# Attention with a tree feed-forward: a slot of two pairs of heads, half-array products together, shared score banks

## What was changed

A slot now carries two pairs of heads (a quad): 128 slots instead of 256. In each slot TensorE first makes the scores of both pairs, then the attended values of the quad three slots back, and after these only full-array products. Both heads' banks are doubled for scores (`ps_s[pair % 2][head]`), the separate banks of transposed probabilities are gone, and the transposes write into the score banks once the scores in them have been masked. The buffers of probabilities go from 4 to 8 pairs, those of minima, totals and inverses from 2 to 4. The values of all rows go through `ps_x`, with one of the four products in slot 3 of the row before; leaf weights go through `ps_o`. All projection weights are transposed and split ahead of the first slot. The other engines' orders follow.

```diff
-    E_LAG, I_LAG, T_LAG, K_LAG, V_LAG, O_LAG = 1, 2, 3, 4, 5, 7
+    QUADS = PAIRS // 2
+    SLOTS = BATCH * QUADS
+    T_LAG, V_LAG, O_LAG = 2, 3, 4
+    LAST = SLOTS + O_LAG
+    PBUF, TBUF, LBUF = 8, 4, 4
...
-        ps_s = [bank("ps_s0"), bank("ps_s1")]
-        ps_p = [bank("ps_p0"), bank("ps_p1")]
+        ps_s = [[bank(f"ps_s{j}{h}") for h in range(2)] for j in range(2)]
...
# TensorE, scores(p): p is a pair, i = p % 2
+                wait(pe, qk_kept, p + 1, turn, PLOOP)
                 for h in range(2):
+                    wait(pe, pt_kept[h], p - 2 * (T_LAG + 1) + 1, turn, PLOOP)
...
-                        last = nc.tensor.matmul(ps_s[h][:, lo:hi], qk[i][d, 0, t * P:(t + 1) * P],
+                        last = nc.tensor.matmul(ps_s[i][h][:, lo:hi], qk[i][d, 0, t * P:(t + 1) * P],
...
# TensorE, transpose_probabilities(p)
+                wait(pe, p_scaled, p + 1, turn, PLOOP)
                 for h in range(2):
+                    wait(pe, low_made[h], min(p + 2 * T_LAG + 1, 2 * SLOTS), turn, PLOOP)
                     for n in range(BLOCKS // P):
+                        last = nc.tensor.transpose(ps_s[p % 2][h][:, n * P:(n + 1) * P],
+                                                   p_sb[p % PBUF][:, h, n * P:(n + 1) * P], ident[:])
...
# TensorE, the slot
+            def slot(q, turn):
+                b, n = q // QUADS, q % QUADS
+                if is_quad(q):
+                    scores(2 * q, turn)
+                    scores(2 * q + 1, turn)
+                if is_quad(q - V_LAG):
+                    attend(q - V_LAG, turn)
+                if n == 0 and is_row(b - 2):
+                    transpose_out(b - 2, turn)
+                if is_quad(q + 1):
+                    project(2 * q + 2, turn)
+                if is_quad(q - T_LAG):
+                    transpose_probabilities(2 * (q - T_LAG), turn)
+                    transpose_probabilities(2 * (q - T_LAG) + 1, turn)
+                if q == 0:
+                    make_lw()
+                    values(0, 0, None)
+                if n < 3 and is_row(b):
+                    values(b, n + 1, turn)
+                if n == 3 and 0 < b + 1 < BATCH:
+                    values(b + 1, 0, turn)
+                if is_quad(q + 1):
+                    project(2 * q + 3, turn)
+                if n == 3 and is_row(b - 1):
+                    leaves_out(b - 1, turn)
+                if is_quad(q - O_LAG):
+                    project_out(q - O_LAG, turn)
+                if n == 0 and is_row(b - 1):
+                    transpose_leaves(b - 1, turn)
                 if n == 1 and is_row(b):
                     gate_logits(b, turn)
                 if n == 2 and is_row(b + 1):
                     transpose_x(b + 1, turn)
...
# ScalarE, the slot
+                if n == 1 and is_row(b - 1):
+                    round_leaves(b - 1, turn)
+                if n == 2 and is_row(b):
+                    gates(b, turn)
+                if is_quad(q - 1):
+                    exponentials(2 * q - 1, 1, turn)
+                if is_quad(q):
+                    exponentials(2 * q, 0, turn)
+                if is_quad(q - V_LAG):
+                    round_attended(q - V_LAG, turn)
+                if is_quad(q):
+                    exponentials(2 * q, 1, turn)
+                if is_quad(q + 1):
+                    keep_projected(2 * q + 2, turn)
+                if is_quad(q - T_LAG):
+                    keep_transposed(2 * (q - T_LAG), turn)
+                    keep_transposed(2 * (q - T_LAG) + 1, turn)
+                if is_quad(q):
+                    exponentials(2 * q + 1, 0, turn)
+                if is_quad(q + 1):
+                    keep_projected(2 * q + 3, turn)
```

More of the change, by code:

```diff
@@ L213, in run, with is_quad @@
         def run(eng, slot):
-            for g in range(FIRST, START):
-                slot(g, None)
+            for q in range(FIRST, START):
+                slot(q, None)
             with eng.Fori(0, TURNS) as turn:
[L218 to L224, removed]
+                for q in range(START, START + LOOP):
+                    slot(q, turn)
+            for q in range(END, LAST + 1):
+                slot(q, None)
+        def is_quad(q):
+            return 0 <= q < SLOTS
         def is_row(b):
@@ L315, in make_lw @@
                 pe.wait_ge(loaded_leaves, 2 * 16)
-                pe.wait_ge(tanh_made, 1)
                 for c in range(LC):
-                    last = nc.tensor.matmul(ps_x[:, c * DM:(c + 1) * DM], lvt[:, c * P:(c + 1) * P], wot[:],
+                    last = nc.tensor.matmul(ps_o[:, c * DM:(c + 1) * DM], lvt[:, c * P:(c + 1) * P], wot[:],
                                             start=True, stop=True)
                 last.then_inc(lw_made, 1)
-            def transpose_probabilities(g, turn):
-                wait(pe, p_scaled, g + 1, turn, LOOP)
-                for h in range(2):
[L327 to L331, removed]
@@ L333, in scores @@
-            def scores(g, turn):
-                wait(pe, qk_kept, g + 1, turn, LOOP)
-                i = g % 2
+            def scores(p, turn):
+                i = p % 2
+                wait(pe, qk_kept, p + 1, turn, PLOOP)
+                if p == 1:
+                    pe.wait_ge(wqk_split, 4)
+                for h in range(2):
+                    wait(pe, pt_kept[h], p - 2 * (T_LAG + 1) + 1, turn, PLOOP)
                 for t, (lo, hi) in enumerate(((0, P), (P, BLOCKS))):
                     for h in range(2):
-                        if t == 0:
-                            wait(pe, low_made[h], g, turn, LOOP)
@@ L340, in scores @@
                         d = slice(h * DH, (h + 1) * DH)
-                        last = nc.tensor.matmul(ps_s[h][:, lo:hi], qk[i][d, 0, t * P:(t + 1) * P],
+                        last = nc.tensor.matmul(ps_s[i][h][:, lo:hi], qk[i][d, 0, t * P:(t + 1) * P],
                                                 qk[i][d, 1, 0:hi - lo], start=True, stop=True)
[L343 to L347, removed]
+                last.then_inc(s_done, 1)
@@ new lines, in transpose_probabilities @@
+            def transpose_probabilities(p, turn):
+                wait(pe, p_scaled, p + 1, turn, PLOOP)
+                for h in range(2):
+                    wait(pe, low_made[h], min(p + 2 * T_LAG + 1, 2 * SLOTS), turn, PLOOP)
+                    for n in range(BLOCKS // P):
+                        last = nc.tensor.transpose(ps_s[p % 2][h][:, n * P:(n + 1) * P],
+                                                   p_sb[p % PBUF][:, h, n * P:(n + 1) * P], ident[:])
+                    last.then_inc(pt_done[h], 1)
@@ L348, in project @@
+            def project(p, turn):
+                b, n = p // PAIRS, p % PAIRS
                 if n == 0:
@@ L351, in project @@
                     pe.wait_ge(wqk_split, 2 * (n // WP + 1))
-                wait(pe, qk_kept, g, turn, LOOP)
+                wait(pe, qk_kept, p, turn, PLOOP)
                 for side in range(2):
@@ L358, in project, with attend @@
                 last.then_inc(qk_done, 1)
-            def attend(g, turn):
-                b, n = g // PAIRS, g % PAIRS
+            def attend(q, turn):
+                b, n = q // QUADS, 2 * (q % QUADS)
                 if n == 0:
                     wait(pe, v_kept, VQ * (b + 1), turn, 2 * VQ)
+                if q == 0:
+                    pe.wait_ge(lw_kept, 1)
                 for h in range(2):
-                    wait(pe, pt_kept[h], g + 2, turn, LOOP)
-                wait(pe, at_split, g // 2, turn, LOOP // 2)
+                    wait(pe, pt_kept[h], 2 * q + 2, turn, PLOOP)
+                wait(pe, at_split, q, turn, LOOP)
                 for j in range(2):
-                    for k, (lo, hi, q) in enumerate(((0, 2 * P, 0), (2 * P, 3 * P, P))):
+                    for k, (lo, hi, c) in enumerate(((0, 2 * P, 0), (2 * P, 3 * P, P))):
                         for h in range(2):
                             col = (2 * (n + j) + h) * DH
-                            last = nc.tensor.matmul(ps_o[h * DH:(h + 1) * DH, j * SEQ + q:(j + 1) * SEQ],
+                            last = nc.tensor.matmul(ps_o[h * DH:(h + 1) * DH, j * SEQ + c:(j + 1) * SEQ],
                                                     v_sb[b % 2][:, k, col:col + DH],
-                                                    pt_sb[(g + j) % PBUF][:, h, lo:hi],
+                                                    pt_sb[(2 * q + j) % TBUF][:, h, lo:hi],
                                                     start=(j == 0 and k == 0), stop=(k == 1),
@@ L378, in attend, with project_out @@
                 last.then_inc(pv_done, 1)
[L380 to L384, removed]
+            def project_out(q, turn):
+                b, n, i = q // QUADS, 2 * (q % QUADS), q % 2
+                wait(pe, at_rounded, q + 1, turn, LOOP)
+                wait(pe, at_split, q + 1, turn, LOOP)
+                if q == 0:
                     pe.wait_ge(wo_split, 1)
@@ L407, in gate_logits @@
```

(165 more changed lines are left out.)

152 lines of the change are left out of this document (56 added, 96 removed).

## The computation

```python
# x: [32, 256, 128]; 16 heads of 64; 255 router nodes, 256 leaves; all f32
xn = (x - mean(x)) / sqrt(var(x) + 1e-5)
Q, K, V = (einsum('hmd,bsm->bshd', W, xn) + b for W, b in ((W_Q, b_Q), (W_K, b_K), (W_V, b_V)))
S = where(causal, -inf, einsum('bqhd,bkhd->bhqk', Q, K))
A = einsum('bhqk,bkhd->bqhd', softmax(S / 8), V).reshape(b, s, 1024)
attention = einsum('em,bqe->bqm', W_O, A) + b_O
gate = sigmoid((xn @ Wq.T) @ routers.T)          # 255 nodes, breadth first
leaf_prob = product of gate or 1 - gate along each of the 256 paths
tree = (leaf_prob @ leaf_values) @ Wout_w.T + Wout_b
out = x + attention + tree
```

## Baseline

| | |
|---|---|
| time, median of three | 1111.56 us |
| profiled execution: time, span | 1112.91 us, 1111.1 us |
| TensorE matmuls busy | 1096.5 us (99%) |
| ScalarE busy | 871.5 us (78%) |
| VectorE busy | 749.4 us (67%) |
| GpSimd busy | 623.4 us (56%) |
| TensorE on the chain that ended last | 97% |
| granted TensorE clock | 1.00 |

### Its profile

How to read it: one execution, slowest core, us unless ns; L and a number is a source line. 1 busy time by engine, 2 the same in 40 slices (tenths; PEclk the granted TensorE clock), 3 DMA queues, 4 the chain that set the end, 5 groups by cost and what they waited for, 6 DMA issues and landing times.

```text
span 1111.1 us, 31016 instructions
## 1 busy us (share of the span) xinstructions
PE 1096.5 (99%) x8982; PEld 858.7 (77%) x8982; DVE 749.4 (67%) x3149; ACT 871.5 (78%) x3049; POOL 623.4 (56%) x907
## 2 busy tenths in 40 slices
PE   7999999999999999999999999999999999999998
PEld 5777777777777777777777777777777777777776
DVE  6766667667766676766667766676766667667654
ACT  6778788778877787887788777878777888778785
POOL 3645665556665456654565645566555655546662
PEclk9999999999999999999999999999999999999999
DMA  4000000000000000000000000000000000000000
GB/s 124 11 11 6 6 10 11 10 10 1 10 11 10 10 3 8 10 10 10 5 5 10 10 11 10 0 10 10 11 10 5 6 10 11 10 10 0 5 6 10
DMA packets 22473, 12.35 MB, mean 11 GB/s; under 512 B 3568, under 2 KB 21744, under 8 KB 22384
## 3 DMA queue, kind: packets, MB, share of 16 engines
q1 hardware_dynamic: 22384, 11.55, 3.7%
HBM read 7.35 MB, written 4.19 MB: 10 GB/s over the span
## 4 chain that ended last, share of the span: by engine, by line
PE 97%; DMA 1%; ACT 0%; DVE 0%; issue 0%; SPq 0%; DVEq 0%; ACTq 0%
PE ps_s L341 20%; PE ps_o L373 17%; PE ps_p L329 15%; PE ps_t L295 10%; PE ps_w L393 10%; PE ps_t L297 5%; PE ps_t L296 5%; PE ps_x L297 3%; PE ps_x L295 3%; PE ps_x L296 3%; PE ps_w L432 3%; PE ps_x L422 1%; DMA bv_b<-in_bv 1%; PE ps_w L401 1%; PE ps_x L443 1%
## 5 line engine op out<-in xcount | busy, mean ns | idle before, releaser
L795 POOL TENSOR_TENSOR p_sb<-p_sb,inv 128x256 f32<-128x256 f32 (+1 forms) x512 | 413.7, 830 | 391.8 <-DVE inv L530 391.8
L695 ACT ACTIVATE p_sb<-p_sb,low 128x128 f32<-128x128 f32 (+1 forms) x1024 | 452.0, 452 | 0.0
L542 DVE CUSTOM_DVE_ANT_0 p_sb<-ps_s,mask 128x128 f32<-128x128 f32 (+1 forms) x1024 | 303.8, 352 | 106.9 <-PE ps_s L341 106.6
L341 PE MATMUL ps_s<-qk 64*128 64x128 f32 (+1 forms) x2048 | 240.5, 350 | 0.1
L714 ACT ACTIVATE at_hi<-ps_o 128x512 fp32r<-128x512 f32 x128 | 76.6, 599 | 175.6 <-PE ps_o L373 175.6
L329 PE MATMUL ps_p<-ident,p_sb 128*128 128x128 f32 x1536 | 210.7, 273 | 2.9 <-DVE pt_sb L523 2.2
L695 ACT ACTIVATION_READ_ACCUMULATOR p_sb<-p_sb,low 128x1 f32 x1024 | 202.5, 198 | 0.0
L373 PE MATMUL ps_o<-pt_sb,v_sb 128*64 128x256 f32 (+1 forms) x2048 | 194.7, 332 | 0.9 <-DVE pt_sb L523 0.9
L373 PEld LDWEIGHTS ps_o<-pt_sb,v_sb 128*64 128x64 f32 x2048 | 126.8, 136 | 71.5 <-issue 33.4
L329 PEld LDWEIGHTS ps_p<-ident,p_sb 128*128 128x128 f32 x1536 | 172.6, 140 | 6.9 <-issue 3.0
L341 PEld LDWEIGHTS ps_s<-qk 64*128 64x128 f32 x2048 | 137.2, 186 | 50.3 <-ACT qk L706 22.2
(11 more groups left out here) (98 smaller groups left out, 1441.5 us busy)
## 6 DMA issues: line engine op xcount, KB each, us to landing
xin<-in_x SPq DMA_DIRECT2D x32, 128.0 KB, 2.1
out<-res SPq DMA_DIRECT2D x32, 128.0 KB, 1.8
wqt<-in_wq_t SPq DMA_DIRECT2D x2, 256.0 KB, 2.9
wkt<-in_wk_t SPq DMA_DIRECT2D x2, 256.0 KB, 3.1
wv_f<-in_wv SPq DMA_DIRECT2D x1, 512.0 KB, 5.4
bv_b<-in_bv SPq DMA_DIRECT2D x1, 512.0 KB, 8.3
wo_f<-in_wo SPq DMA_DIRECT2D x1, 512.0 KB, 5.5
lvt<-in_leaf_values_t SPq DMA_DIRECT2D x1, 128.0 KB, 4.6
```

The costliest lines, as they stand in the source:

```text
L341: last = nc.tensor.matmul(ps_s[h][:, lo:hi], qk[i][d, 0, t * P:(t + 1) * P], qk[i][d, 1, 0:hi - lo], start=True, stop=True)
L542: last = V.tensor_tensor_reduce(p[:, h, lo:hi], ps_s[h][:, lo:hi], mask[:, lo:hi], 1.0, MASKED, ALU.add, ALU.min, low[i][:, h, t:t + 1])
L695: last = A.activation(p[:, h, lo:hi], p[:, h, lo:hi], ACT.Exp, bias=low[i][:, h, t:t + 1], scale=-1.0, accum_out=total[i][:, h, t:t + 1])
L795: last = G.tensor_tensor(p[:, :, lo:hi], p[:, :, lo:hi], r[:, :, t:t + 1].to_broadcast([P, 2, hi - lo]), ALU.mult)
```

## Expected

TensorE was taken to bound the kernel. From about 1111 us, 38 us for fewer boundaries and 5 us for gathered transposes come off, 3 us for the start and 4 us for short waits go back: 1075 us, 8 in 10 between 1062 and 1092.

## Measured

The kernel now needs 6.8% less time.

The changed kernel takes 1036.53 us (median of four runs, 1034.83 to 1037.04) against 1111.69 us for the kernel before on the same chip. The ratio is 0.9321, with a 95% interval of 0.9305 to 0.9338: 75 us, where about 37 were forecast.

The account below looks back on a forecast made before the run.

Parts of the forecast that it names:

- TensorE's own stream sets the time: Whole kernel: TensorE, busy for 1096.5 of 1111.1 us, bounds it; only changes to its stream or its waits move the end.
- the change removes three of six boundaries between shapes per two pairs: TensorE's order: the old one crosses six boundaries between half-array and full-array work per two pairs of heads, the new three.
- The price of a boundary, 0.09 to 0.12 us: TensorE, between half-array and full-array work: each boundary costs 0.09 to 0.12 us, read from spacing of neighbouring full-array instructions.
- The product 3 x 0.10 x 128 = 38 us: TensorE: three boundaries fewer at 0.10 us in each of 128 slots give 38 us.
- 5 us for the gathered transposes: TensorE's transposes of probabilities: gathering them in one block should save some 5 us.
- 3 us for the start: Start of the kernel: it now waits for all the weights, which gives back about 3 us.
- 4 us for short waits: Short waits, place not named: they give back 4 us of the gain.
- ScalarE's order would fit by half a microsecond: ScalarE's slot: keeping each projection before TensorE needs its bank or the next scores fits by about half a microsecond.
- The room in ScalarE: ScalarE's slot of 8.3 us: it uses 6.8 us, so 1.5 us of room is left.
- the slower side that was feared: ScalarE's order does not fit: 0.4 us of waiting in 128 slots, 51 us, gives about 1123 us; chance of slower 0.09.

## Review

### Why the prediction was right in direction and half in size

**The main cause.** The kernel took 1036.5 us where 1075 were forecast. The gain is 75 us, and not 37, because TensorE changes its shape (full array, halves by rows for the scores, halves by columns for the attended values) three times per two pairs of heads, not six, and each change costs about 0.2 us: 3 x 0.2 x 128 slots = 77 us. Smaller savings (shorter waits, gate logits that no longer stand behind transposes) and a longer start and end nearly cancel. With the attended values moved between the two blocks of scores, one change of shape more and otherwise the same work, the kernel took 1062.4 us, not 1036.5 (0.9539 of the kernel before, not 0.9321), and the slot 0.2 us more. With the old kernel's slots, banks and buffers kept and only one change less (and VectorE's split moved out of the way), it took 1095.0 us against 1114.2 on that chip. With the value products set between the transposes, which parts like blocks but leaves the order of the shapes alone, it took 1039.5 us (0.9331, not 0.9321: within the intervals the same).

**That TensorE's own stream sets the time: right.** It is busy for 98% of the span, 99% before, it makes up 97% of the chain of work that ended last in both, and its named waits did not shrink (11.7 us, then 13.8 us). Short waits need not be named, but in the times from start to start they gave only 0.08 us per row, under 3 us in all. So the gain is hardly in waiting.

**That the change removes three of six boundaries between shapes per two pairs: right.** A row of the batch falls from 34.03 to 31.41 us, and 2.4 of these 2.6 us are in the scores and in full-array blocks that had half-array work beside them.

**The price of a boundary, 0.09 to 0.12 us: the step that failed.** It was read from the full-array instructions alone, from the extra spacing of the last one ahead of the scores and of the first one behind them. The trace of the kernel before shows that half correctly. The other half lies inside the half-array block and can't be seen where every block of scores has the same length: eight score instructions took 0.85 us with a change on either side, and eight more behind them 0.66. A score block between full-array work thus cost 0.19 inside, 0.09 ahead and 0.12 behind, 0.4 us for two changes. The product 3 x 0.10 x 128 = 38 us should have been 3 x 0.20 x 128 = 77 us. The Trainium skill, "TensorEngine Tiling (Array Packing)", section "Key Properties", says that changing the tiling mode drains the TensorEngine. The traces agree: at every change of shape in the middle of both, into the scores, on to the attended values and out, the first weight load starts with its own matmul (within 3 ns), as at 566.57, 568.09 and 569.54 us below. The next load runs ahead of its matmul (569.64 against 569.76), and so does the first load of the transposes, whose shape is that of the work before them (570.24 against 570.35). What was left out is that a change also costs time inside the half-array block. That the drain accounts for all of the 0.20 us is not shown.

TensorE's weight loads and matmuls of the changed kernel, as its timeline shows them:

```profile
566.57 1.18 PEld L308 LDWEIGHTS ps_s<-qk 64*128 64x128 f32 x16
568.09 1.28 PEld L350 LDWEIGHTS ps_o<-pt_sb,v_sb 128*64 128x64 f32 x16 [0.33 <-issue]
569.54 0.19 PEld L273 LDWEIGHTS ps_t<-xt_hi,wqk_hi 128*128 128x128 f32 x1 [0.17 <-issue]
569.64 0.19 PEld L274 LDWEIGHTS ps_t<-xt_lo,wqk_hi 128*128 128x128 f32 x1
...
570.24 1.34 PEld L318 LDWEIGHTS ps_s<-ident,p_sb 128*128 128x128 f32 x12
571.55 0.19 PEld L273 LDWEIGHTS ps_x<-wv_hi,xt_hi 128*128 128x128 f32 x1
```

```profile
566.58 1.58 PE L308 MATMUL ps_s<-qk 64*128 64x128 f32 x16
568.09 1.52 PE L350 MATMUL ps_o<-pt_sb,v_sb 128*64 128x256 f32 x16
569.54 0.39 PE L273 MATMUL ps_t<-xt_hi,wqk_hi 128*128 128x256 f32 x1
569.76 0.28 PE L274 MATMUL ps_t<-xt_lo,wqk_hi 128*128 128x256 f32 x1
...
570.35 1.47 PE L318 MATMUL ps_s<-ident,p_sb 128*128 128x128 f32 x12
571.58 0.48 PE L273 MATMUL ps_x<-wv_hi,xt_hi 128*128 128x512 f32 x1
```

**5 us for the gathered transposes: too much, by little.** Parting them again costs 0.09 us per row in the trace, 3 us in all, and 1 us in the measured times, less than their intervals. The gate logits, which no longer stand behind transposes, gave 0.08 us per row, 2.5 us in all; no term of the sum was for that.

**3 us for the start: right; 4 us for short waits: not found as such.** The first scores start 3.0 us later. In the middle the waits became fewer, not more; the end behind the start of the last scores is 2.4 us longer.

**That ScalarE's order would fit by half a microsecond: right for the first projection.** ScalarE's copy of the first projection ends 0.3 to 0.7 us before the second projection starts into the same bank, 0.5 us in most slots, as here (571.85 against 572.36 us):

```profile
571.39 0.46 ACT L686 ACTIVATE qk<-ps_t,bkt 128x256 f32<-128x256 f32 x1
572.36 0.28 PE L273 MATMUL ps_t<-xt_hi,wqk_hi 128*128 128x256 f32 x1
```

The margin behind the second projection is smaller: its copy ends 0.2 to 0.4 us before the next scores in three slots of four, and in the fourth only as they start. The room in ScalarE was put too high: the slot came down to 7.85 us (31.41/4) and ScalarE is busy for 6.87 of it (879.3/128), which leaves 1.0 us, not 1.5. With the first projection moved between the scores, which makes the attended values later by one block and two changes, ScalarE stood idle for them, 1.64 us in one slot, and the kernel took 1134.5 us. With ScalarE's copy of the attended values then moved behind the copy of the projection it took 1096.8 us. So the slower side that was feared, put at 51 us, exists and came to 39 us in that kernel (by the ratios to the kernel before), but the changed kernel keeps clear of it.

### What to carry to other kernels

Where a trace has blocks of half-array work between full-array work, count the changes of shape and price one by the whole block, not by the spacing of its neighbours: two like blocks in a row against one show the part that hides inside. Gather work of one shape, across pipeline stages if need be; halves by rows next to halves by columns still pay. After moving a block on TensorE, look at which engine takes its result in program order and what it holds back, as a wait of that kind hid the whole gain of 19 us when the attended values of the old kernel were moved to the end of their slot.

### What the runs showed that was not expected

- A wait can be hidden by the drawn length of matmuls. In the kernel with the projection between the scores, the value products took 1.03 us to the next start, not 0.78, and the profile names almost no idle time for it (6.0 us in 4 waits, in the whole span). Starts show it, idle times don't.
- Running dry costs beyond the wait. In that same kernel the projection that had waited took 0.815 us, not 0.70, as its first instruction was again 0.22 us from its second; that looks like the exit from half-array work (0.81 us), though no shape changed there. With the wait gone it took 0.715.
- The same 16 instructions of attended values took 1.45 us whatever stood ahead of them or behind them: value products, scores, the output projection or transposes.
- Full-array work behind transposes pays a little without a change of shape. The first gate logit product took 0.20 us to the next start behind transposes (kernel before) and 0.12 behind the output projection (changed kernel). The first weight load behind transposes runs ahead of its matmul by only 0.03 us (571.55 against 571.58 above), where 0.10 to 0.12 is usual between other full-array blocks.
